# Gated cross-attention block: the second input split on ScalarE and VectorE in another bank, and a GELU chunk rounded on ScalarE

### Which function is being tuned?

```python
def block(x, ctx, g_xattn, g_ffn):          # cut to what matters
    x = x + tanh(g_xattn) * attention(layernorm(x), ctx)   # 16 heads of 8, softmax, W_o, b_o
    h = gelu(layernorm(x) @ ternary(W1).T + b1)            # 128 -> 512
    return x + tanh(g_ffn) * (h @ ternary(W2).T + b2)      # 512 -> 128

def ternary(w):
    scale = maximum(mean(abs(w)), 1e-8)
    return clip(round(w / scale), -1, 1)
```

### Which lines change?

The second input is turned into `pR` instead of `pB`, later in the period. ScalarE rounds it straight from there into `x2hi`, VectorE subtracts it there into `x2lo`, entry by entry; `x2T` and GpSimd's splitting are gone. GpSimd's normalisation subtracts the mean, so VectorE's `negmean` is gone. ScalarE rounds the fourth GELU chunk of each group; VectorE's roundings and subtractions are interleaved. A ternary weight takes two operations for four, in periods 27 to 30. The last copy of y is made in halves, and the residual banks change places.

```diff
-TERNARY = {B - LEAD: (0, 0), B - 3: (0, 1), B - 1: (1, 0), B: (1, 1)}
+TERNARY = {B - 5: (0, 0), B - 4: (0, 1), B - 3: (1, 0), B - 2: (1, 1)}
-        zbank = [pR, pB]
+        zbank = [pB, pR]
...
 # GpSimd
-                    pool.tensor_scalar(xh2[:, k % 2], x2[:, k % 2], negmean[:, 1 - n % 2:2 - n % 2],
-                                       rstd[:, n % 2, 0:1], ALU.add, ALU.mult).then_inc(xh2_made, 1)
+                    pool.tensor_scalar(xh2[:, k % 2], x2[:, k % 2], mv[:, 1 - n % 2, 0, 0:1],
+                                       rstd[:, n % 2, 0:1], ALU.subtract, ALU.mult).then_inc(xh2_made, 1)
-            def split_x2(g):
...
-                pool.tensor_copy(x2hi[:, g % XRING], x).then_inc(x2_high, 1)
-                pool.wait_ge(x2_high, g + 1)
-                pool.tensor_tensor(x2lo[:, g % XRING], x, x2hi[:, g % XRING].bitcast(F32), ALU.subtract
...
 # ScalarE
+                    if c == FC - 1:
+                        act.wait_ge(gelued, (g + 1) * FC)
+                        if g >= 2:
+                            act.wait_ge(y_done, g - 1)
+                        act.copy(hhi[:, g % 2, c], hT[:, c]).then_inc(h_rounded, 1)
...
-                m = n - 5
-                if live(T, m):
-                    after(act, xh2_turned, T, m)
-                    e = entry(T, m)
-                    act.copy(x2T[:, bass.ds(e * P, P)], pB[:, 0:P]).then_inc(xh2_copied, 1)
                 exp(T, n, 0)
...
                 exp(T, n, 1)
 
+                m = n - 4
+                if live(T, m):
+                    after(act, xh2_turned, T, m)
+                    act.copy(x2hi[:, bass.ds(entry(T, m) * P, P)], pR[:, 0:P]).then_inc(xh2_rounded, 1)
+
                 m = n - 1
...
 # VectorE
-                    dve.tensor_scalar(negmean[:, s:s + 1], mv[:, s, 0, 0:1], -1.0, None, ALU.mult)
...
+            def split_x2(T, m):
+
+                if live(T, m):
+                    at = bass.ds(entry(T, m) * P, P)
+                    after(dve, xh2_rounded, T, m)
+                    dve.tensor_tensor(x2lo[:, at], pR[:, 0:P], x2hi[:, at].bitcast(F32), ALU.subtract
+                                      ).then_inc(x2_split, 1)
...
+                if not isinstance(T, int) or n < OVERLAP:
+                    split_x2(T, n - 4)
                 if isinstance(T, int) and n in TERNARY:
...
-            for g in range(2, GROUPS):
-                split_h(g, range(FC - 1))
-                residual(g - 2)
-                split_h(g, [FC - 1])
+            for g in range(1, GROUPS):
+                high(g, 1)
+                low(g, 0)
+                high(g, 2)
+                low(g, 1)
+                if g < 3:
+                    split_x2(0, B - 3 + g)
+                low(g, 2)
+                if g >= 2:
+                    residual(g - 2)
+                if g + 1 < GROUPS:
+                    high(g + 1, 0)
+                low(g, 3)
...
 # TensorE
             def turn_o(T, n):
                 after(pe, o_copied, T, n)
+                after(pe, x2_split, T, n - 3)
                 after(pe, on_made, T, n - 1)
...
             def turn_xh2(T, n):
                 after(pe, xh2_made, T, n)
-                after(pe, x2_made, T, n + 2)
+                after(pe, on_made, T, n + 2)
                 if isinstance(T, int):
-                    after(pe, xh2_copied, T, n - 1)
-                pe.transpose(pB[:, 0:P], xh2[:, n % 2], ident[:, :]).then_inc(xh2_turned, 1)
+                    after(pe, x2_split, T, n - 1)
+                pe.transpose(pR[:, 0:P], xh2[:, n % 2], ident[:, :]).then_inc(xh2_turned, 1)
...
                 scores(T, n + 2, 2)
-                turn_xh2(T, n - 5)
                 keyed_scores(T, n, 0)
...
                     turn_on(T, n - 2)
+                    turn_xh2(T, n - 4)
                     probs_v(T, n - 1, 1)
```

More of the change, by code:

```diff
@@ L55 @@
 GROUPS = B // GROUP
-XRING = 4
 OVERLAP = B + 1
@@ L148, in build @@
         ctx_sb = sb("ctx_sb", [D, RING, P])
-        x2T = sb("x2T", [D, B * P])
-        x2hi = sb("x2hi", [D, XRING, GROUP * P], F32R)
-        x2lo = sb("x2lo", [D, XRING, GROUP * P], F32R)
+        x2hi = sb("x2hi", [D, B * P], F32R)
+        x2lo = sb("x2lo", [D, B * P], F32R)
         w_attn = sb("w_attn", [D, 4, D])
@@ L157, in build @@
         wr = sb("wr", [P, 2, FF], F32R)
-        tern = sb("tern", [P, 2, FF])
+        tern = sb("tern", [P, FF])
         wsum = sb("wsum", [P, 2])
@@ L172, in build @@
         ve = sb("ve", [P, 2, 2])
-        negmean = sb("negmean", [P, 2])
         rstd = sb("rstd", [P, 2, 2])
@@ L248, in build @@
         exped, max_copied, o_copied, on_copied = sem("exped"), sem("max_copied"), sem("o_copied"), sem("on_copied")
-        xh_copied, v_copied, first_made, x2_kept, xh2_copied = (
-            sem("xh_copied"), sem("v_copied"), sem("first_made"), sem("x2_kept"), sem("xh2_copied"))
+        xh_copied, v_copied, first_made, x2_kept, xh2_rounded = (
+            sem("xh_copied"), sem("v_copied"), sem("first_made"), sem("x2_kept"), sem("xh2_rounded"))
         nsplit, rstd_made, mid_made, parts_made, xh2_made = (
@@ L255, in build @@
         hidden, gelued, y_done, res_made = sem("hidden"), sem("gelued"), sem("y_done"), sem("res_made")
-        x2_high, x2_split, h_high, h_split = sem("x2_high"), sem("x2_split"), sem("h_high"), sem("h_split")
+        x2_split, h_rounded, h_high, h_split = sem("x2_split"), sem("h_rounded"), sem("h_high"), sem("h_split")
         y_copied, y_turned = sem("y_copied"), sem("y_turned")
@@ L410, in period @@
                                        ).then_inc(parts_made, 1)
-                if isinstance(T, int) and B - LEAD <= n < B - LEAD + XRING:
-                    split_x2(n - B + LEAD)
-            def split_x2(g):
[L417 to L420, removed]
-                pool.tensor_copy(x2hi[:, g % XRING], x).then_inc(x2_high, 1)
-                pool.wait_ge(x2_high, g + 1)
-                pool.tensor_tensor(x2lo[:, g % XRING], x, x2hi[:, g % XRING].bitcast(F32), ALU.subtract
-                                   ).then_inc(x2_split, 1)
             periods(pool, period)
-            for g in range(XRING, GROUPS):
-                split_x2(g)
         @block.scalar
@@ L459, in gelu, with copy_y @@
                                    ).then_inc(gelued, 1)
-            def copy_y(g):
+                    if c == FC - 1:
[3 more added lines that the diff above has]
+                        act.copy(hhi[:, g % 2, c], hT[:, c]).then_inc(h_rounded, 1)
+            def copy_y(g, entries=range(GROUP)):
                 act.wait_ge(y_done, g + 1)
@@ L465, in copy_y @@
                     act.wait_ge(y_turned, g - 1)
-                act.activation(yT[:, g % 2], ybank[g % 2][:, :], ACT.Identity, bias=b2_col).then_inc(y_copied, 1)
+                at = slice(entries.start * P, entries.stop * P)
+                act.activation(yT[:, g % 2, at], ybank[g % 2][:, at], ACT.Identity, bias=b2_col).then_inc(y_copied, 1)
             def period(T, n):
@@ L551, in _ @@
             period(0, OVERLAP)
-            gelu(1)
+            gelu(1, range(2))
             period(0, OVERLAP + 1)
+            gelu(1, range(2, FC))
             copy_y(0)
-            gelu(2)
+            gelu(2, range(2))
             period(0, OVERLAP + 2)
-            period(0, OVERLAP + 3)
+            gelu(2, range(2, FC))
             copy_y(1)
@@ L560, in _ @@
                 gelu(g)
-                copy_y(g - 1)
-            copy_y(GROUPS - 1)
+                if g < GROUPS - 1:
+                    copy_y(g - 1)
+            copy_y(GROUPS - 2)
+            for half in HALVES:
+                copy_y(GROUPS - 1, half)
         @block.vector
@@ L592, in ternary @@
             def ternary(i, half):
-                w, step = (w1, w2)[i], 3 + 3 * i
+                w = (w1, w2)[i]
                 if half == 0:
[L596 to L600, removed]
-                else:
[L602 to L606, removed]
+                    dve.wait_ge(wstep, 3 + i)
+                    dve.tensor_scalar(tern[:, :], w[:, :], wscale[:, 2, i:i + 1], None, ALU.is_lt).then_inc(wstep, 1)
+                else:
+                    dve.wait_ge(wstep, 4 + i)
+                    dve.scalar_tensor_tensor(out=wr[:, i], in0=w[:, :], scalar=wscale[:, 1, i:i + 1],
+                                             in1=tern[:, :], op0=ALU.is_gt, op1=ALU.subtract).then_inc(w_made, 1)
             def row_max(T, m, u):
@@ L742, in low @@
             def low(g, c):
-                dve.wait_ge(h_high, g * FC + c + 1)
+                if c < FC - 1:
+                    dve.wait_ge(h_high, g * (FC - 1) + c + 1)
+                else:
+                    dve.wait_ge(h_rounded, g + 1)
                 dve.tensor_tensor(hlo[:, g % 2, c], hT[:, c], hhi[:, g % 2, c].bitcast(F32), ALU.subtract
@@ L756, in residual @@
                                          op0=ALU.mult, op1=ALU.add).then_inc(res_made, 1)
[L758 to L764, removed]
-            period(0, OVERLAP)
```

(54 more changed lines are left out.)

### What does the profiler show before the change?

The page is one execution under the profiler, slowest core; times in us unless marked ns, Lnnn a source line. Parts: engine busy times, 40 slices in busy tenths (PEclk is TensorE's granted clock), DMA queues, the critical chain, the costliest instruction groups (busy, mean ns, idle before and its releaser), DMA issues.

```text
span 240.3 us, 8505 instructions
## 1 busy us (share of the span) xinstructions
PE 213.0 (89%) x2694; PEld 164.3 (68%) x2694; DVE 209.1 (87%) x595; ACT 161.2 (67%) x431; POOL 145.9 (61%) x323
## 2 busy tenths in 40 slices
PE   2785889999999999999999999989979994989972
PEld 1344567878888888888888888767757552656641
DVE  7894768889999999999999998898765979999993
ACT  2433347678878887888788878767779863467631
POOL 6634568666788677867877788898752449030000
PEclk9997799999999999999999999999999997699998
DMA  5957776786665666667566666563000000111114
GB/s 155 314 151 192 228 201 178 205 226 175 180 181 177 173 189 180 179 179 191 158 190 174 187 182 180 143 165 100 2 7 4 0 3 0 46 44 44 44 45 131
DMA packets 41915, 33.05 MB, mean 138 GB/s; under 512 B 28384, under 2 KB 36448, under 8 KB 41888
## 3 DMA queue, kind: packets, MB, share of 16 engines
q1 hardware_dynamic: 41456, 31.86, 47.4%
q10 hardware_dynamic: 432, 0.86, 1.2%
HBM read 23.92 MB, written 8.39 MB: 134 GB/s over the span
## 4 chain that ended last, share of the span: by engine, by line
PE 28%; POOL 18%; issue 17%; DVE 17%; DMA 8%; SPq 8%; ACT 1%; POOLq 1%; DVEq 0%
PE pO L827 7%; DVE hhi L740 6%; PE pT L810 5%; PE pS L797 5%; SPq L316 4%; DMA part_dram<-parts 3%; DVE hlo L744 3%; POOL parts L397 3%; POOL parts L409 2%; POOL rstd L357 2%; PE pR L840 2%; DMA ctx_sb<-ctxT 2%; POOL xs L386 2%; DMA qa<-nT 2%; DVE res L753 2%
## 5 line engine op out<-in xcount | busy, mean ns | idle before, releaser
L614 DVE TENSOR_REDUCE nmax<-pS 128x4 f32<-128x512 f32 x128 | 87.2, 687 | 13.0 <-PE pS L797 11.1
L450 ACT ACTIVATE probs<-pT 128x512 f32<-128x512 f32 x128 | 76.7, 605 | 5.1 <-PE pT L810 1.2
L357 POOL TENSOR_TENSOR rstd<-ve,mhalf 128x1 f32<-128x1 f32 (+1 forms) x43 | 28.2, 656 | 49.0 <-DVE ve L634 47.9
L797 PE MATMUL pS<-ka,qa 96*128 96x128 bf16 x512 | 50.6, 224 | 2.7 <-DMA ka<-part_dram 2.5
L810 PE MATMUL pT<-qa,ka 128*128 128x128 bf16 x512 | 49.3, 219 | 1.0 <-DMA qa<-nT 0.6
L827 PE MATMUL pO<-probs,va 128*18 128x128 f32 x1024 | 40.5, 276 | 0.0
L797 PEld LDWEIGHTS pS<-ka,qa 96*128 96x128 bf16 x512 | 33.7, 99 | 9.8 <-DVE nmax L614 4.0
L810 PEld LDWEIGHTS pT<-qa,ka 128*128 128x128 bf16 x512 | 36.5, 98 | 3.5 <-DMA qa<-nT 1.1
L827 PEld LDWEIGHTS pO<-probs,va 128*18 128x18 f32 x1024 | 22.5, 97 | 7.6 <-issue 0.4
L744 DVE TENSOR_TENSOR hlo<-hT,hhi 128x512 fp32r<-128x512 f32 x32 | 25.5, 797 | 1.1
L397 POOL TENSOR_TENSOR parts<-rest,zeros 128x256 bf16<-128x256 f32 x29 | 21.1, 728 | 1.4 <-DVE rest L727 1.4
(11 more groups left out here) (118 smaller groups left out, 471.1 us busy)
## 6 DMA issues: line engine op xcount, KB each, us to landing
qa<-part_dram SPq DMA_DIRECT2D x32, 288.0 KB
ka<-part_dram SPq DMA_DIRECT2D x96, 96.0 KB
part_dram<-parts SPq DMA_DIRECT2D x32, 192.0 KB, 3.1
ctx_sb<-ctxT SPq DMA_DIRECT2D x16, 128.0 KB, 3.6
out<-res SPq DMA_DIRECT2D x7, 256.0 KB, 2.3
xs<-x SPq DMA_DIRECT2D x2, 384.0 KB, 6.4
w_ffn<-W_ffn ACTq DMA_DIRECT2D x1, 514.5 KB, 6.4
qa<-nT SPq DMA_DIRECT2D x32, 12.0 KB
```

What stands on the lines that cost most here:

```text
L357: pool.tensor_tensor(rstd[:, s, which], ve[:, 1 - s, which], mhalf[:, which], ALU.pow).then_inc(rstd_made, 1)
L450: act.activation(probs[:, n % 2, u], pT[u % 2][:, :], ACT.Exp, scale=float(DK) ** -0.5).then_inc(exped, 1)
L614: dve.tensor_reduce(nmax[:, m % 2, u * QUAD:(u + 1) * QUAD], pS[u % 2][:, :].rearrange("p (h s) -> p h s", h=QUAD), AX.X, ALU.max, negate= ...
L797: mm = pe.matmul(pS[u % 2][:, j * P:(j + 1) * P], qa[0:MROW, n % RING, h], ka[0:MROW, n % RING, h], start=True, stop=True)
```

### How long did it take before?

| | |
|---|---|
| median of 3 runs | 243.43 us |
| profiled execution | 242.14 us, span 240.3 us |
| busy: TensorE / VectorE / ScalarE / GpSimd | 213.0 / 209.1 / 161.2 / 145.9 us |
| from 100 to 128 us (loop): TensorE / VectorE / ScalarE / GpSimd busy | 28.00 / 26.32 / 22.70 / 21.66 us |
| from 198 to 214 us: the same | 12.20 / 15.69 / 7.87 / 8.40 us |
| from 214 to 241 us: the same | 19.12 / 21.84 / 12.37 / 0.00 us |
| VectorE, last two ternary operations of the second weight, at 186.24 and 186.96 us | 0.68 and 0.69 us |
| ScalarE, one GELU chunk; one copy of y | 0.69 us; 0.69 us |

### Faster or slower?

Run time went down by 3.1%.

| | before | after |
|---|---|---|
| median | 243.4 us (242.96 to 243.76, 4 runs) | 235.72 us (234.5 to 238.36, 4 runs) |
| ratio | | 0.969 (95% interval 0.9648 to 0.9733) |
| profiled execution, its span | 242.14, 240.3 us | 235.82, 233.7 us |
| busy: TensorE / VectorE / ScalarE / GpSimd | 213.0 / 209.1 / 161.2 / 145.9 us | 209.7 / 199.9 / 164.3 / 140.5 us |
| 100 to 128 us: VectorE / GpSimd | 26.32 / 21.66 us | 26.64 / 22.93 us |

The kernel is faster by 7.7 us, 3.1%; the 238.36 us is a slow run, which the ratio leaves out. Where the gain came from is read by cutting both spans at the same events: the start of VectorE's operation that makes the second input `x2` of an entry (before L660, after L653).

What follows compares the result with a forecast made beforehand. TensorE was taken to be busy throughout the loop, and VectorE to set the end after about 187 us. 243.4 - 5.6 - 3.6 - 1.4 + 0.8 + 1.8 = 235.4 us, with 231.0 to 240.5 us holding it 8 times in 10.

Steps and rivals of the forecast that it cites:

- GpSimd's splitting stretched VectorE's last stretch by 5.6 us: After about 187 us: GpSimd's second-input splits slow VectorE's roundings and subtractions beside them; removing that work gives -5.6 us.
- One rounding to ScalarE and the order of the rest: GELU chunks: one rounding in four moved, subtractions no longer wait for the rounding just before; 0.6 us for six groups, -3.6 us.
- ScalarE just below VectorE: GELU chunk groups: with the moved rounding, ScalarE has some 4 us a group, just below VectorE.
- The ternary weights: Second weight's last two operations, in front of the first chunks, go earlier or away: -1.4 us.
- Three subtractions of the second input in the last stretch: Three of VectorE's added 128x128 subtractions, about 0.27 us each, fall into the last stretch: +0.8 us.
- The loop, 1.8 us: Loop: VectorE's added subtraction waits for ScalarE and holds up the next turn into that bank; +1.8 us over the loop.
- The way to a slower kernel: Shared bank: TensorE, ScalarE and VectorE stall in a circle, 0.45 us for some 27 entries, 12 us, about 246 us; slower 0.10.

### Why was the prediction right?

It said 235.4 us, and 235.72 us came, 7.7 us less than before. The main cause of the gain is the one it named: GpSimd no longer works beside VectorE at the end of the kernel, which is worth 5.5 to 5.7 us. "The last stretch" below runs from VectorE's operation that makes the 32nd and last second input to the end of the span: 45.92 us before, 36.08 us after. "The loop" runs from the 5th to the 23rd of these operations: 86.77 us before, 89.14 us after.

- **GpSimd's splitting stretched VectorE's last stretch by 5.6 us, and the change takes it away: right, and the main cause of the gain.** In the kernel before, with only GpSimd's last four splits cut from 512 to 8 columns, the time fell by 5.5 us (ratio 0.9774, 0.9695 to 0.9854) and the last stretch from 45.92 to 40.27 us; a rounding went back from 0.83 to 0.42 us, a subtraction from 1.63 to 0.69 us. The Trainium skill, "SBUF — State Buffer", section "Who interferes with whom", says that a VectorE instruction with two SBUF inputs and a GpSimd instruction that reads SBUF exclude each other, and that the later one is blocked until the first ends. The trace agrees nearly: VectorE's subtraction started behind GpSimd's and ended at 200.12 us, 0.55 us after GpSimd's end at 199.57 us; alone it took 0.69 us. The roundings have one input and were stretched as well; no run here shows why.
- **One rounding to ScalarE and the order of the rest, 3.6 us: right in kind, 2.8 to 4.4 us in size.** With VectorE rounding all four chunks, each followed by its subtraction, a group took 4.91 us; with the four in the changed order 4.40; with three, as changed, 4.14. The prediction had 0.6 us a group for these 0.77. Over the last stretch the three kernels took 40.47, 38.18 and 36.08 us. Of the 2.10 us between the last two, 1.60 us is TensorE's clock: in the second profile it was at its lower level (granted clock 0.50) for 3.3 us, in the third at 1.00, and the changed code took 37.68 us in another profile with the same fall. So at that clock the order is worth 2.29 us and the moved rounding 0.50 us, each read from one profile of either kernel. The prediction put ScalarE just below VectorE and didn't count TensorE's work; it is TensorE that sets the end, with 16 products at 0.23 us and four turns that fill the 4.1 us of a group back to back.
- **The ternary weights, 1.4 us: not tested by a run.** The stretch between the 23rd and 32nd entry, where they lie, fell by 2.1 us. One of the eight old operations took 1.48 us beside GpSimd's splitting at 155.92 us where the like of it took 0.48 us at 182.73 us, which the prediction had not counted; the new waits of VectorE for ScalarE's rounding in that stretch, 0.5 to 1.45 us each, work against it.
- **Three subtractions of the second input in the last stretch, 0.8 us: too much.** Two of the three lie there, at 0.28 us each. The last stretch took 40.47 us with the changed kernel's two subtractions and the old order of the chunk work, and 40.27 us in the kernel before with the late splits cut, which has none. These two kernels differ in other places too, so the 0.2 us is a net.
- **The loop, 1.8 us: 2.4 us, for a reason that was not shown.** The prediction took VectorE's added subtraction, held up by ScalarE, as the cause. In the loop that subtraction waited for ScalarE for 0.2 us in sum, and with it cut to 8 columns the loop took 89.08 us for 89.14. So neither its length nor its wait is the cause. Small waits of TensorE's weight loads came up (0.9 us at the first input's projection, 0.0 before); with the projection moved out of that wait it vanished there, 2.2 us came at another turn, and the loop took 89.98 us. TensorE is full there (89.0 us busy of 89.1) and VectorE nearly (84.9 us); what makes the period longer stays open. GpSimd's slower normalisation (below) is a candidate that was not tried alone; VectorE's waits for GpSimd in the loop make 0.6 us, where there were none before.
- **Not in the prediction: the start, +3.0 us to the 5th entry.** The two profiles with the old loop reached it at 66.29 and 68.38 us, six with the changed one (two of them with a further edit in the loop) at 67.70 to 70.99 us. The ranges overlap, so part of it is scatter; from the second to the third entry it took 5.89 us or more in all six and 5.34 and 5.67 us in the two, so a part may belong to the change. This stays open.
- **The way to a slower kernel**, the shared bank closing a circle through three engines at 0.45 us an entry, didn't come: the loop lost 0.13 us an entry, whatever the reason.
- **The last copy of y in halves, and the exchanged residual banks**: neither was tried alone. From the last whole residual to the end it took 5.5 us before and 5.75 us after, so no gain is to be seen there.

So the large term was right in its mechanism and its size, and the second in its mechanism. That the sum came within 0.3 us is partly luck: the last two stretches gave 12.0 us where its terms for them add up to 9.8, the loop took 0.6 us more than counted, and the start took 3.0 us that no term held.

### What carries over to other kernels?

When an engine's operations last twice their usual time in one stretch, look for a neighbour that works beside them before counting instructions; here it was GpSimd. Price its removal by the difference to undisturbed rows. Where an engine rounds and then subtracts what it rounded, put an independent operation between the two: here 0.5 us a group of 4.9 came from order alone, with the same operations. When one engine is relieved, count the next one's work per group from rows (16 products at 0.23 us and turns here): that, not the freed time, ends the gain. Before the lengths of a stretch in two profiles are put down to two edits, compare the granted clock in it: here it made 1.6 us of a difference of 2.1 us.

### What did the runs show of the hardware that had not been expected?

GpSimd's normalisation of 128x128 by two per-partition operands took 452 ns as add and multiply in the loop before, and 797 ns as subtract and multiply in the loop after, with the mean read from another tile; the two forms were not run apart. A rounding whose subtraction followed at once took 0.45 us to the next start, and 0.33 us where another operation came between, though its own duration was 0.42 us in both. With the same code in the last stretch, TensorE's clock fell to its lower level there in two profiles and stayed at 1.00 in the changed kernel's. In all three TensorE had stood idle for 2.3 us shortly before, waiting for ScalarE's copy of y (2.30, 2.32 and 2.32 us); what decides between the two is open.
